# Softmax division moved ahead of the transposes, q and k chunks in a PSUM bank of their own, attention and MLP in one block

## The chip, the cores and the metric

The kernel runs on one core of one Trainium2 chip. The metric is the device time of one execution in microseconds (us). A core has five engines that run their own instruction streams and meet at semaphores: PE (matrix products and transpositions), DVE, ACT and POOL (elementwise work), and SP, which here only issues DMAs. PE writes to PSUM, which has eight banks; the other engines read it from there.

## The reference, cut to what matters

Eight sequences of 256 tokens, 512 wide, in float32. A transformer layer with 16 heads of 32 comes first: self-attention, cross-attention to a context, an MLP. A style step on the result follows, which the change does not touch.

```python
scores = einsum('bhqd,bhkd->bhqk', q, k) / sqrt(32)
scores = scores * mask - 10000.0 * (1.0 - mask)
probs  = softmax(scores)                    # exp, then divided by the row's sum
attn   = einsum('bhqk,bhkd->bhqd', probs, v)
h = h + attention(layernorm(h)) @ w_ao      # self, then the same with the context
h = h + gelu(layernorm(h) @ w1 + b1) @ w2 + b2
```

## The kernel before

Products of full precision are made of three passes: every operand x is held as a rounded half `x_hi` and a rest `x_lo = x - x_hi`, and a product is hi·hi + lo·hi + hi·lo. So behind each tensor that becomes an operand stand a "round" (ACT or POOL) and a "split" (DVE, two inputs).

`attention_phase` runs 16 steps, g = 0 to 15: the eight sequences with self-attention, then the eight with cross-attention (which also rounds and splits the context). A step has eight slots, u = 0 to 7, one pair of heads each. The order is written out by hand, and each engine runs its share of a slot in program order. In slot u, PE makes the scores of pair u (L757, four matmuls), transposes the probabilities of pair u-2 (L769, `turn_probs`; in slots 0 and 1 these are pairs 6 and 7 of the step before), and, spread over the slots, weighs v with the probabilities for a group of two pairs (L790), projects the output of the step before (`project_o`, L686 with 512 columns, slot 5), transposes the next step's normalised x (`turn_x`, L695, slot 1) and projects the next step's q and k in four chunks of two tiles (`project_qk`, L686 with 256 columns, slots 3, 4, 6, 7) and its v (at the end of slot 7).

DVE masks the scores of pair u: one 128x1024 operation from PSUM (L559), then four 128x256 operations with two SBUF inputs that add the mask and take the row maximum (L570). ACT copies the transposed probabilities (L428), makes the four exps of pair u with their sums (L418), scales the transposed x (`scale_y`, L389, slot 1) and rounds q and k (L408). POOL rounds x (`round_y`, L294), the context (L303) and the attention output (`round_cx`, L319), and adds the bias row to the residual (`bias_res`, L308, once a step at its end, as soon as SP has loaded the residual, L184). SP's queue holds, in each step, 24 DMAs that lay q and k out by heads (L169, `stack`), then the store of a finished step and that load.

The exps are not divided by their sums at first. For each group of two pairs DVE takes the reciprocals (L577), spreads them over the head's columns (L581), PE transposes them (L779) into bank `ps_r`, ACT copies them (L435), and DVE multiplies the weighed v with them (L591, `scale_cx`); POOL and DVE then round and split the whole output (L319, `split_cx`). All four q and k chunks, turn_x, v and the output projection share the two banks `ps_p`, one tile to a bank, with a wait for the split (L527) of the tile that was there.

`mlp_phase` is a block of its own behind a barrier: it loads x and the weights through a two-chunk stage, rounds and splits eight chunks of w1 and w2 (L1038, L1082), normalises (L1099) and transposes x, and only then begins with the first `hidden` product (L1171).

## Time and profile before

| | us |
|---|---|
| median of three runs | 1976.3 (1975.76 to 1980.47) |
| profiled execution | 1973.59, of which span 1971.8 |
| busy: PE, DVE, ACT, POOL | 1648.4, 1223.2, 993.4, 315.0 |
| first scores of step 1, 7, 9, 15 | 86.72, 371.04, 482.27, 770.58 |
| last output projection of attention ends | 820.80 |
| first hidden product of the MLP | 856.24 |
| MLP ends, style step | about 1206, then to the end |

The span is what the trace covers; times below are counted from its start. A step is read from the first scores on PE (L757) to the next step's. Idle time in brackets behind a row is that of its engine just before it, with what ended it.

### The profile page before, as it was taken

The page shows a single profiled execution, that of the slowest core. Times are in us where ns is not written, and L with a number is a line of the kernel's source. Part 1 is how long each engine was busy: PE and PEld are TensorE (multiplying, and loading weights), DVE is VectorE, ACT ScalarE, POOL GpSimd, SP SyncE. Part 2 cuts the span into 40 slices and gives each one's busy share as a digit, 9 for nine tenths or more (in the row PEclk, how much of TensorE's full clock was granted, in tenths as well). Part 3 has the DMA queues.
Part 4 walks back from the last instruction along what each step waited for, and adds up shares of the span by engine and source line. Part 5 has one row for each costly group of instructions (what it writes and reads, how often), then busy time and mean ns, then how long its engine had stood idle before and what let it go on. Part 6 is the DMA issues. An engine that isn't in the chain of part 4 may idle for free. (4 is left out here: it accounts for less than half of the span.)

```text
span 1971.8 us, 32886 instructions
## 1 busy us (share of the span) xinstructions
PE 1648.4 (84%) x11072; PEld 1120.0 (57%) x11072; DVE 1223.2 (62%) x2391; ACT 993.4 (50%) x2099; POOL 315.0 (16%) x333
## 2 busy tenths in 40 slices
PE   5888889788888889559999999179888888888984
PEld 4777777677777777458888888142232332322320
DVE  5777777778777777352222221177687877777852
ACT  3766666656666666341211111015566665566664
POOL 3011111111111111121212221000110211202102
PEclk9999999999999999779999999559899988899986
DMA  6344434644444443241100000535445634455311
GB/s 198 75 96 99 106 96 107 166 112 122 115 117 115 118 111 86 91 150 34 43 33 32 32 22 22 152 103 122 102 105 132 151 85 127 132 117 119 89 35 44
DMA packets 138364, 192.83 MB, mean 98 GB/s; under 512 B 20252, under 2 KB 72100, under 8 KB 138244
## 3 DMA queue, kind: packets, MB, share of 16 engines
q1 hardware_dynamic: 136228, 184.98, 36.4%
q0 software_dynamic: 2016, 6.29, 1.1%
q8 instruction: 70, 1.15, 0.3%
q14 instruction: 50, 0.41, 0.1%
HBM read 89.56 MB, written 42.47 MB: 67 GB/s over the span
## 5 line engine op out<-in xcount | busy, mean ns | idle before, releaser
L1781 DVE TENSOR_REDUCE style_mx<-style_ps_a 128x2 f32<-128x1024 f32 x256 | 305.0, 1218 | 46.4 <-PE style_ps_a L1985 46.2
L1659 ACT ACTIVATE style_probs<-style_ps_s 128x1024 f32<-128x1024 f32 x256 | 261.3, 1021 | 132.8 <-PE style_ps_s L2009 132.6
L418 ACT ACTIVATE attn_sc<-attn_sc,attn_neg_max 128x256 f32<-128x256 f32 x512 | 254.2, 501 | 65.9 <-DVE attn_neg_max L570 64.6
L570 DVE CUSTOM_DVE_ANT_0 attn_sc<-attn_sc,attn_mask_add 128x256 f32<-128x256 f32 x512 | 210.3, 466 | 18.4 <-DVE attn_sc L559 0.2
L1111 DVE TENSOR_TENSOR mlp_g_lo<-mlp_g,mlp_g_hi 128x512 fp32r<-128x512 f32 x64 | 50.1, 783 | 270.9 <-POOL mlp_g_hi L1007 270.9
L428 ACT ACTIVATE attn_probs_t<-attn_ps_t 128x1024 f32<-128x1024 f32 x128 | 130.8, 1022 | 163.0 <-PE attn_ps_t L769 162.8
L2009 PEld LDWEIGHTS style_ps_s<-style_q_stack,style_k_stack 51*128 51x128 f32 x512 | 50.8, 195 | 284.8 <-ACT style_probs L1659 246.3
L559 DVE TENSOR_TENSOR attn_sc<-attn_ps_s,attn_mask_mul 128x1024 f32<-128x1024 f32 x128 | 155.6, 1216 | 84.0 <-PE attn_ps_s L757 61.3
L1056 ACT ACTIVATE mlp_g<-mlp_ps_h,mlp_b_col 128x256 f32<-128x256 f32 x128 | 53.7, 471 | 294.7 <-PE mlp_ps_h L1171 294.7
L2009 PE MATMUL style_ps_s<-style_q_stack,style_k_stack 51*128 51x512 f32 x512 | 137.0, 532 | 67.5 <-ACT style_probs L1659 58.4
L1171 PE MATMUL mlp_ps_h<-mlp_y_hi,mlp_w_hi 128*128 128x256 f32 x512 | 145.4, 284 | 21.2 <-DVE mlp_y_lo L1105 21.2
L769 PE MATMUL attn_ps_t<-attn_ident,attn_sc 128*128 128x128 f32 x1024 | 137.8, 279 | 17.1 <-ACT attn_probs_t L428 17.1
L2028 PE MATMUL style_ps_m<-style_probs,style_vv 128*32 128x512 f32 x1024 | 148.9, 656 | 0.0
L2028 PE MATMUL style_ps_d<-style_probs,style_ones 128*32 128x512 f32 x1024 | 146.3, 645 | 0.0
L1171 PE MATMUL mlp_ps_h<-mlp_y_hi,mlp_w_lo 128*128 128x256 f32 x512 | 144.6, 282 | 0.0
L1171 PE MATMUL mlp_ps_h<-mlp_y_lo,mlp_w_hi 128*128 128x256 f32 x512 | 144.2, 282 | 0.0
L686 PE MATMUL attn_ps_p<-attn_y_hi,attn_w_hi 128*128 128x256 f32 x384 | 115.7, 301 | 27.6 <-ACT attn_x_ln L397 13.8
L1985 PE MATMUL style_ps_a<-style_k_stack,style_q_stack 49*128 49x512 f32 x512 | 113.6, 440 | 26.0 <-DMA style_k_stack<-style_qk_rows 16.5
L769 PEld LDWEIGHTS attn_ps_t<-attn_ident,attn_sc 128*128 128x128 f32 x1024 | 118.8, 144 | 19.8 <-issue 19.7
L1171 PEld LDWEIGHTS mlp_ps_h<-mlp_y_hi,mlp_w_hi 128*128 128x128 f32 x512 | 98.1, 192 | 24.0 <-issue 21.6
L686 PE MATMUL attn_ps_p<-attn_y_hi,attn_w_lo 128*128 128x256 f32 x384 | 111.5, 290 | 0.0
L686 PE MATMUL attn_ps_p<-attn_y_lo,attn_w_hi 128*128 128x256 f32 x384 | 111.0, 289 | 0.0
(175 smaller groups left out, 3563.5 us busy)
## 6 DMA issues: line engine op xcount, KB each, us to landing
attn_q_stack<-attn_qk_hi SPq DMA_DIRECT2D x256, 64.0 KB, 2.1
style_qk_rows<-style_qk_hi SPq DMA_DIRECT2D x32, 512.0 KB, 2.8
attn_k_stack<-attn_qk_hi SPq DMA_DIRECT2D x240, 64.0 KB, 2.0
style_q_stack<-style_qk_rows SPq DMA_DIRECT2D x32, 384.0 KB, 6.6
style_k_stack<-style_qk_rows SPq DMA_DIRECT2D x32, 384.0 KB, 9.0
attn_q_stack<-attn_qk_lo SPq DMA_DIRECT2D x128, 64.0 KB, 2.0
x<-attn_x_res SPq DMA_DIRECT2D x16, 512.0 KB, 3.0
mlp_stage<-in_w SPq DMA_DIRECT2D x8, 1024.0 KB, 5.3
```

The source lines that it names most:

```text
L418: nc.scalar.activation(sc[:, u % NS, h, t, :], sc[:, u % NS, h, t, :], ACT.Exp, bias=neg_max[:, u % NS, h, t:t + 1], scale=-1.0, accum_out ...
L428: nc.scalar.activation(probs_t[:, grp % 2, 2 * (u % 2):2 * (u % 2) + 2, :, :], ps_t[:, :, :, :], ACT.Copy).then_inc(probs_made, 1)
L559: nc.vector.tensor_tensor(sc[:, s, :, :, :].rearrange("p h t k -> p h (t k)"), ps_s[:, :, :, :].rearrange("p h t k -> p h (t k)"), mask_mu ...
L570: nc.vector.tensor_tensor_reduce(out=sc[:, s, h, t, :], in0=sc[:, s, h, t, :], in1=mask_add[:, t, :], scale=-1.0, scalar=3e38, op0=ALU.add ...
L686: ins = nc.tensor.matmul(out, l_slice(lhs[a], k), r_slice(rhs[w], k), start=(n == 0), stop=(n == 3 * steps - 1))
L769: ins = nc.tensor.transpose(ps_t[:, h, k, t * P:t * P + P], sc[:, u % NS, h, t, k * P:k * P + P], ident[:, :])
L1171: ins = nc.tensor.matmul(ps_h[:, m % 2, i, :], w[:, k, col:col + P], a[:, par, k, :], start=(n == 0), stop=(n == 3 * KT - 1))
L1659: nc.scalar.activation(probs[:, hg % 2, 2 * m:2 * m + 2, i, :], ps_s[:, :, :], ACT.Exp, scale=SCALE).then_inc(exped, 1)
L1781: nc.vector.tensor_reduce(mx[:, 2 * (m % 2) + i, m // 2 % 4::4], ps_a[:, half_of(b, key), :, :], axis=AX.X, op=ALU.max).then_inc(turn_read, 1)
L1985: ins = nc.tensor.matmul(ps_a[:, half_of(b, key), e, :], q_stack[64 * e:64 * e + K_SCORE, p, j, t * P:t * P + P], k_stack[64 * e:64 * e + ...
L2009: ins = nc.tensor.matmul(ps_s[:, e, :], k_stack[64 * e:64 * e + K_MAX, par, j, col:col + P], q_stack[64 * e:64 * e + K_MAX, par, j, :], st ...
L2028: ins = nc.tensor.matmul((ps_m, ps_d)[is_sum][2 * D * h:2 * D * h + 2 * D, :], lhs, probs[:, hg % 2, h, i, :], start=(half == 0 and i == 0 ...
```

## The change: what it does

Three things are changed.

First, the probabilities are divided by their sums before they are transposed: as soon as the exps of a pair are made, DVE takes that pair's reciprocals (128x4), and POOL multiplies the four 128x256 tiles of exps in place with them (`norm_probs`). PE's transposes wait for that, where they waited for the exps. The spreading, transposing and copying of the reciprocals, the multiplication of the output and its rounding on POOL are gone; ACT rounds each group of the output from PSUM and DVE splits it from there.

Second, the bank that held the transposed reciprocals holds q and k chunks 0 and 3 (`ps_q`); chunks 1 and 2 stand in the two `ps_p` banks, one chunk to a bank. A chunk is rounded and split when both tiles are there, and no product waits inside a chunk.

Third, attention and MLP are sections of one block with tiles that share memory. SP and POOL load the MLP's constants, x and weights during attention's last step, ACT and DVE round and split four weight chunks there, PE transposes the first x in slot 1 and makes the first three hidden products between attention's last pairs.

The loads of the second layer's weights on POOL are also issued at other places, and POOL's work in a step is put in slots. The core of the diff:

```diff
+        def qk_tile(c, i):
+
+            return ps_q[:, i, :] if c in (0, 3) else ps_p4[:, 2 * (c - 1) + i, :]
...
+        mlp.load_x(sp, 0)
         step(G - 2, (1, 1, 1), more=False)
         step(G - 1, (1, 1, 1), last=True, more=False)
+        sp.wait_ge(scored, PAIRS * G)
+        mlp.load_w(sp, 4)
+        mlp.load_w(sp, 5)
+        mlp.load_x(sp, 1)
+        sp.wait_ge(o_summed, NT * G)
...
-                def round_cx(g, first=False):
-                    n_cx_made = counted_to(pool, GROUPS * g + GROUPS)
-                    n_o_summed = counted_to(pool, NT * g)
+        def norm_probs(g, u):
+            n_recip_made = counted_to(pool, PAIRS * g + u + 1)
             pool.wait_ge(ident_made, 1)
-                    pool.wait_ge(cx_made, n_cx_made)
-                    if not first:
-                        pool.wait_ge(o_summed, n_o_summed)
-                    nc.gpsimd.tensor_scalar(cx_hi[:, :, :], cx[:, :, :], 1.0, 0.0, ALU.mult, ALU.add
-                                            ).then_inc(cx_hi_made, 1)
+            pool.wait_ge(recip_made, n_recip_made)
+            for i in range(4):
+                h, t = i // 2, i % 2
+                ins = nc.gpsimd.tensor_scalar(sc[:, u % NS, h, t, :], sc[:, u % NS, h, t, :],
+                                              recip[:, u % NS, h, t:t + 1], 0.0, ALU.mult, ALU.add)
+            ins.then_inc(normed, 1)
...
         def step(g, cross_next=False, first=False, last=False, more=True):
-                    if not last:
+            for u in range(PAIRS):
+                if u > 0:
+                    norm_probs(g, u - 1)
+                elif not first:
+                    norm_probs(g - 1, PAIRS - 1)
+                if u == 1:
+                    if last:
+                        mlp.round_y(pool, 0, 0)
+                    else:
                         round_y(g + 1)
-                        if cross_next:
+                if u == 3 and cross_next and not last:
                     round_c(g + 1)
-                    if not first:
-                        round_cx(g - 1, isinstance(g, int) and g == 1)
+                if u == 6:
+                    if more:
+                        make_rstd(g + 2)
+                    elif not last:
+                        mlp.make_rstd(pool, 0)
                     if isinstance(g, int) and g == B:
                         load_w(3)
+                    if isinstance(g, int) and g == B - 2:
+                        load_w(0)
+                if u == 7 and not first:
+                    if isinstance(g, int) and g == B:
                         pool.wait_ge(rows_loaded[1], 2 * DMA)
-                    if more:
-                        make_rstd(g + 2)
-                    if not first:
                     bias_res(g)
...
+        pool.wait_ge(v_summed, NT * G)
+        mlp.load_w(nc.gpsimd, 0)
+        mlp.load_w(nc.gpsimd, 1)
+        mlp.load_w(nc.gpsimd, 2)
+        pool.wait_ge(stacked[0], stacked_by(G - 1))
+        pool.wait_ge(stacked[1], stacked_by(G - 1))
+        mlp.load_w(nc.gpsimd, 3)
         step(G - 1, True, last=True, more=False)
-                round_cx(G - 1)
+        norm_probs(G - 1, PAIRS - 1)
+        mlp.round_g(pool, 0, 0)
...
-                def copy_recip(g, grp):
...
+        def round_cx(g, grp, par):
+            act.wait_ge(pv_summed, GROUPS * g + grp + 1)
+            if grp == 0 and not (isinstance(g, int) and g < 2):
+                act.wait_ge(o_summed, NT * (g - 1))
...
+                if last and u == 1:
+                    mlp.scale_y(act, 0)
+                if last and 2 <= u < 6:
+                    mlp.round_w(act, u - 2)
...
-                def scale_cx(g, grp, first=False):
...
+        def recips(g, u):
+            dve.wait_ge(exped, 4 * (PAIRS * g + u + 1))
+            nc.vector.reciprocal(recip[:, u % NS, :, :], sums[:, u % NS, :, :]).then_inc(recip_made, 1)
+
+        def split_cx(g, grp, par):
+            dve.wait_ge(cx_hi_made, GROUPS * g + grp + 1)
+            nc.vector.tensor_tensor(cx_lo[:, par, grp, :], ps_c[:, 0:S], cx_hi[:, par, grp, :].bitcast(F32),
                                     ALU.subtract).then_inc(cx_lo_made, 1)
                 mask_scores(g, u, first, a)
+                if u > 0:
+                    recips(g, u - 1)
+                elif not first:
+                    recips(g - 1, PAIRS - 1)
...
+                if last and u == 2:
+                    mlp.split_y(dve, 0, 0)
+                if last and 3 <= u < 7:
+                    mlp.split_w(dve, u - 3)
...
-                        if a:
-                            pe.wait_ge(c_copied, 2 * (g - B) + 2)
+                if not (isinstance(g, int) and g == 0):
+                    pe.wait_ge(qk_lo_made, NQK * g)
+            if c == 3:
+                pe.wait_ge(qk_lo_made, NQK * g + 2)
...
-                        if c > 0:
-                            pe.wait_ge(qk_lo_made, NQK * g + 2 * c - 1 + i)
...
-                        pe.wait_ge(qk_lo_made, NQK * g + NQK - 1 + j)
+                pe.wait_ge(qk_lo_made, NQK * g + 4 + 2 * j)
...
-                    pe.wait_ge(exped, 4 * (PAIRS * g + u) + 4)
+            pe.wait_ge(normed, PAIRS * g + u + 1)
...
+                if u == 1 and last:
+                    pe.wait_ge(v_made, NT * G)
+                    mlp.turn_x(pe, 0)
...
+        turn_probs(G - 1, PAIRS - 2)
+        weigh_v(G - 1, GROUPS - 2, 1)
+        pe.wait_ge(multiplied, PAIRS * G)
+        mlp.hidden(pe, 0, 0, 0)
+        turn_probs(G - 1, PAIRS - 1)
+        mlp.hidden(pe, 0, 1, 0)
+        weigh_v(G - 1, GROUPS - 1, 1)
+        mlp.hidden(pe, 0, 2, 0)
```

POOL's order in the loop of self steps. `attn_y_hi` is round_y, `attn_cx_hi` round_cx, `attn_rstd` the next norm's deviation, `attn_x_res` the residual. Before:

```order
L294 TENSOR_SCALAR attn_y_hi<-attn_x_ln 128x1024
L43 ISA
L319 TENSOR_SCALAR attn_cx_hi<-attn_cx 128x1024
L43 ISA
L281 TENSOR_SCALAR attn_rstd<-attn_mean_var 128x2
L283 REGISTER_ALU
L284 TENSOR_TENSOR attn_rstd<-attn_rstd,attn_neg_half 128x2
L307 ISA
L308 TENSOR_TENSOR attn_x_res<-attn_x_res,attn_bo_row 128x1024
```

In the changed kernel, with the division of a pair (`attn_sc`, L342) in each slot (three slots in the middle are left out):

```order
L342 TENSOR_SCALAR attn_sc<-attn_sc,attn_recip 128x256 x4
L43 ISA
L342 TENSOR_SCALAR attn_sc<-attn_sc,attn_recip 128x256 x4
L43 ISA
L318 TENSOR_SCALAR attn_y_hi<-attn_x_ln 128x1024
...
L43 REGISTER_ALU
L342 TENSOR_SCALAR attn_sc<-attn_sc,attn_recip 128x256 x4
L43 ISA
L305 TENSOR_SCALAR attn_rstd<-attn_mean_var 128x2
L307 REGISTER_ALU
L308 TENSOR_TENSOR attn_rstd<-attn_rstd,attn_neg_half 128x2
L43 REGISTER_ALU
L342 TENSOR_SCALAR attn_sc<-attn_sc,attn_recip 128x256 x4
L331 ISA
L332 TENSOR_TENSOR attn_x_res<-attn_x_res,attn_bo_row 128x1024
```

The rounding of x comes behind two pairs' divisions; the output's rounding is gone; the residual's bias stands behind pair 6's division and ahead of pair 7's, which is the first row of the loop.

POOL between the last two steps in the changed kernel (names in brackets: the semaphores that a row waits for; `mlp_w_raw` are raw chunks of w1, `attn_stacked` counts q and k laid out by heads):

```order
L332 TENSOR_TENSOR attn_x_res<-attn_x_res,attn_bo_row 128x1024 [waits attn_res_loaded]
L983 DMA mlp_w_raw_90<-in_w 128x4x512 [waits attn_v_summed]
L983 DMA mlp_w_raw_91<-in_w 128x4x512
L983 DMA mlp_w_raw_92<-in_w 128x4x512
L983 DMA mlp_w_raw_93<-in_w 128x4x512 [waits attn_stacked1,attn_stacked0]
L342 TENSOR_SCALAR attn_sc<-attn_sc,attn_recip 128x256 [waits attn_recip_made,attn_ident_made]
L342 TENSOR_SCALAR attn_sc<-attn_sc,attn_recip 128x256 x3
L342 TENSOR_SCALAR attn_sc<-attn_sc,attn_recip 128x256 [waits attn_recip_made,attn_ident_made]
L342 TENSOR_SCALAR attn_sc<-attn_sc,attn_recip 128x256 x3
L1030 TENSOR_SCALAR mlp_y_hi_116<-mlp_y 128x1024 [waits attn_v_summed,mlp_y_made,attn_ident_made]
```

The four loads, the last of them with a wait for the last step's stacks, stand between the residual's bias of step 14 and the division of that step's pair 7.

## Rows read from the trace of the kernel before

**Rows 1.** Windows: us, PE, PEld, DVE, ACT, POOL busy, PEclk, DMA share, GB/s

```profile
229.37:276.75 47.38, 41.84 (x322) 35.03 (x320) 35.91 (x104) 30.38 (x88) 5.58 (x5) 1.00 0.42 100
579.28:627.48 48.20, 42.47 (x329) 35.86 (x328) 38.17 (x107) 31.33 (x90) 7.51 (x6) 1.00 0.46 116
770.58:820.80 50.22, 39.81 (x269) 29.34 (x267) 31.59 (x95) 27.61 (x80) 6.84 (x4) 0.86 0.19 50
```

**Rows 2.** Timeline of PE, self step 4: start, us, what, [idle before <- releaser]

```profile
229.37 0.64 PE L757 MATMUL attn_ps_s<-attn_k_stack,attn_q_stack 96*128 96x256 f32 x4
234.74 1.09 PE L695 MATMUL attn_ps_p<-attn_ident,attn_x_ln 128*128 128x128 f32 x8 [1.10 <-DVE attn_v L537]
241.30 1.06 PE L769 MATMUL attn_ps_t<-attn_ident,attn_sc 128*128 128x128 f32 x8 [1.00 <-ACT attn_probs_t L428]
243.14 0.39 PE L686 MATMUL attn_ps_p<-attn_y_hi,attn_w_hi 128*128 128x256 f32 x1 [0.78 <-DVE attn_y_lo L513]
247.48 0.38 PE L779 MATMUL attn_ps_r<-attn_ident,attn_recip_b 128*128 128x128 f32 x2
253.60 0.50 PE L686 MATMUL attn_ps_p<-attn_wo_hi,attn_cx_hi 128*128 128x512 f32 x1 [0.33 <-DVE attn_qk_lo L527]
271.02 0.50 PE L686 MATMUL attn_ps_p<-attn_w_hi,attn_y_hi 128*128 128x512 f32 x1 [1.69 <-DVE attn_qk_lo L527]
276.75 0.64 PE L757 MATMUL attn_ps_s<-attn_k_stack,attn_q_stack 96*128 96x256 f32 x4
```

**Rows 3.** Timeline of PE in a cross step, and of ACT in step 7

```profile
594.20 0.38 PE L686 MATMUL attn_ps_p<-attn_y_hi,attn_w_hi 128*128 128x256 f32 x1 [1.66 <-ACT attn_x_ln L397]
380.27 1.91 ACT L382 ACTIVATE attn_w_hi<-attn_w_raw 128x2048 fp32r<-128x2048 f32 x1 [4.25 <-DMA attn_w_raw<-in_w_qkv]
```

**Rows 4.** Timeline of POOL: bias_res at the starts of steps 4 and 5

```profile
229.70 2.37 POOL L308 TENSOR_TENSOR attn_x_res<-attn_x_res,attn_bo_row 128x1024 f32<-128x1024 f32 x1 [17.41 <-DMA attn_x_res<-in_x]
276.80 2.37 POOL L308 TENSOR_TENSOR attn_x_res<-attn_x_res,attn_bo_row 128x1024 f32<-128x1024 f32 x1 [17.13 <-DMA attn_x_res<-in_x]
```

**Rows 5.** Timeline of DVE around those two, and at round_y

```profile
230.14 1.23 DVE L559 TENSOR_TENSOR attn_sc<-attn_ps_s,attn_mask_mul 128x1024 f32<-128x1024 f32 x1 [6.16 <-PE attn_ps_s L757]
231.51 0.85 DVE L570 CUSTOM_DVE_ANT_0 attn_sc<-attn_sc,attn_mask_add 128x256 f32<-128x256 f32 x1
240.69 1.25 DVE L570 CUSTOM_DVE_ANT_0 attn_sc<-attn_sc,attn_mask_add 128x256 f32<-128x256 f32 x1
241.87 1.21 DVE L513 TENSOR_TENSOR attn_y_lo<-attn_x_ln,attn_y_hi 128x1024 fp32r<-128x1024 f32 x1
278.89 0.56 DVE L570 CUSTOM_DVE_ANT_0 attn_sc<-attn_sc,attn_mask_add 128x256 f32<-128x256 f32 x1
```

**Rows 6.** Groups by line and shape, POOL

```profile
L1007 POOL TENSOR_SCALAR mlp_g_hi<-mlp_g 128x512 fp32r<-128x512 f32 x64 | 41.9, 654 | 274.7 <-ACT mlp_g L1056 232.1 <-issue 42.6
L294 POOL TENSOR_SCALAR attn_y_hi<-attn_x_ln 128x1024 fp32r<-128x1024 f32 x16 | 17.6, 1101 | 155.9 <-ACT attn_x_ln L389 124.8 <-issue 31.0
```

**Rows 7.** Timeline of ACT, slot 1 of step 4

```profile
236.35 0.51 ACT L418 ACTIVATE attn_sc<-attn_sc,attn_neg_max 128x256 f32<-128x256 f32 x1 [0.70 <-DVE attn_neg_max L570]
238.34 1.91 ACT L389 ACTIVATE attn_x_ln<-attn_ps_p,attn_lnb,attn_lns 128x256 f32<-128x256 f32 x4
```

**Rows 8.** Timeline of SP's queue: first stack DMA and load_res; last k stack

```profile
253.61 2.52 SPq L169 DMA_DIRECT2D attn_q_stack<-attn_qk_hi  x4
272.55 0.39 SPq L184 DMA_DIRECT2D attn_x_res<-in_x  x1
780.33 2.51 SPq L169 DMA_DIRECT2D attn_k_stack<-attn_qk_lo  x4
```

**Rows 9.** Timeline of PE and a DVE group: where the MLP begins

```profile
856.24 0.55 PE L1171 MATMUL mlp_ps_h<-mlp_y_hi,mlp_w_hi 128*128 128x256 f32 x1 [21.18 <-DVE mlp_y_lo L1105]
885.84 1.85 PE L1156 MATMUL mlp_ps_x<-mlp_ident,mlp_x_ln 128*128 128x128 f32 x8 [4.32 <-DVE mlp_x_ln L1099]
L1082 DVE TENSOR_TENSOR mlp_w_lo<-mlp_stage,mlp_w_hi 128x2048 fp32r<-128x2048 f32 x8 | 18.2, 2290 | 15.8 <-ACT mlp_w_hi L1038 15.8
```

More of the change, by code:

```diff
@@ new lines, in gelus, with scalar, step @@
+    def gelus(act, b, m):
+        act.wait_ge(h_summed, M * b + m + 1)
+        if isinstance(b, int) and b == 0 and m < 2:
+            act.wait_ge(attn.pv_summed, attn.groups * (attn.steps - 1))
+        else:
+            act.wait_ge(g_lo_made, M * b + m - 1)
+        for i in range(2):
+            nc.scalar.activation(g[:, m % 2, i, :], ps_h[:, m % 2, i, :], ACT.Gelu_apprx_tanh,
+                                 bias=b1_col[:, 2 * m + i:2 * m + i + 1]).then_inc(g_made, 1)
+    def scalar(act):
+        def step(b, first=False, last=False):
+            for m in range(M):
+                if not (first and m == 0):
+                    gelus(act, b, m)
+                if first and m < 4:
+                    round_w(act, 4 + m)
+                if m == 5 and not last:
+                    scale_y(act, b + 1)
+        step(0, first=True)
+        with act.Fori(1, B - 1) as b:
+            step(b)
+        step(B - 1, last=True)
```

1761 lines of the change are left out of this document (869 added, 892 removed).

## The prediction

> **What bounds the kernel now.** I read the windows first: in a self step of 47.38 us and a cross step of 48.20 PE is busy 41.8 and 42.5, the others less [rows 1]. So a step costs PE's work plus the places where PE waits. The timeline of PE shows where they are [rows 2]: at the start of a step, up to the first q/k chunk, and once at its end. From the step's first scores at 229.37 to the first chunk at 243.14 are 13.77 us, with waits of 1.10, 1.00 and 0.78 among others; from there to the next step's scores at 276.75 are 33.61, in which the waits that end on another engine are 0.33 at the output projection and 1.69 ahead of v. So a step has two parts: a head that is a chain over all engines, and a body that is PE's. The head's chain in slot 1: PE transposes pair 7, then x; ACT makes pair 1's exps and scales y from 238.34 for 1.91 [rows 7]; POOL rounds y; DVE splits it from 241.87 for 1.21 [rows 5], and PE starts the chunk 0.06 later. In a cross step the chunk stands at 594.20, 14.92 after that step's start at 579.28, with a wait of 1.66 for ACT [rows 1, 3]. Behind attention PE does nothing for the MLP from 820.80 to 856.24, 35.44 us [rows 1, 9].
>
> **The lock between POOL and DVE.** The timelines of POOL and DVE are read together [rows 4, 5]. bias_res begins at 229.70 and takes 2.37, to 232.07; DVE's masking from PSUM begins at 230.14 and takes its usual 1.23; the following addition, with two inputs in SBUF, begins at 231.51 and takes 0.85. A step later bias_res begins 0.05 instead of 0.33 after the scores, and that addition takes 0.56. Round_y blocks one for 1.25 at 240.69. So the two-input operation waits for a POOL operation that is under way, and the one from PSUM does not. The Trainium skill's "SBUF — State Buffer", section "Who interferes with whom", states it as a lock that whoever issues first holds for the whole instruction, between a DVE instruction with two SBUF inputs and a GpSimd one that reads SBUF; the trace agrees (0.85 against 0.56 as bias_res ends later). By that rule alone every division on POOL could block four additions; that is a rival below, and its price is taken from rows.
>
> **Part 1, the division on POOL.** Its operation is not in the trace. The nearest rows are POOL's one-input operation at 512 columns, 0.654, and at 1024, 1.101 [rows 6]: 0.87 ns a column, so 0.43 at 256 columns; four make 1.7 a pair. Bounds: 0.25 each (a quarter of 1.101, with no fixed part), 1.1 a pair; 0.65 each, 2.6 a pair. I take 1.7. In slots 3 to 7 a division begins behind the mask of the next pair, and the next thing on DVE with two SBUF inputs is at least a 1.23 masking further on; slots there are 5 us or more. It is hidden. In the head it is not, because pair 7's division can only begin when DVE has masked the new step's pair 0. Counted from the step's first scores: masking 0.77 to 3.55, reciprocals to 3.8, division of pair 7 to 5.5, its transposes (1.06 [rows 2]) to 6.5, x's transposes to 7.5 (in before 6.5: 234.74 plus 1.09), ACT's copy to 7.5, exps of pair 1 (four at 0.49 spacing) to 9.5, scale_y to 11.4, round_y to 12.5. Then split_y (1.21) and the division of pair 1 (1.7) contend, both over by about 15.4; pair 1's transposes stand on PE ahead of the chunk. First chunk at about 16.3: 2.5 later than 13.77, and 1.3 later than 14.92 (the cross head is long for another reason, which the later start partly covers).
>
> In the body, PE loses the transposes of reciprocals (0.38 a group at 247.48 [rows 2], a little of it under its neighbours; two of the four groups lie in the body, I take 0.62), and gains a wait of about 0.7 at pair 3's transposes, whose division stands behind round_y and the late pairs. In a cross step the rounded context stands behind two more divisions, another 0.7. What DVE and ACT save (the spread, the product, the copy) lies off PE's path, but for the head, where the sum above has it.
>
> **Part 2, the banks.** v's wait of 1.69 is for the split of the chunk just before it, which now lies in another bank; it goes, and with it the 0.3 at the output projection. Next late is DVE's split of chunk 2, long done. Self body: 33.61 - 1.69 - 0.33 - 0.62 + 0.75 = 31.7, 1.9 less. Cross body: 33.28 (579.28 + 48.20 less 594.20) to 32.4, 0.9 less.
>
> **What the shorter body triggers.** bias_res's time is set by SP's queue, not by PE: stacks begin at 253.61, right behind the second chunk's split, and the residual's load at 272.55 stands behind 24 of them and a store [rows 8]. It starts 23.2 us after that split; the next step's scores now come only about 21.2 after it. So bias_res moves from 0.05 to 0.33 behind the scores to about 2.0, and the four additions of pair 0 start at 2.14: they wait for most of its 2.37. I take 2.2 a step, against 0.2 to 0.5 in rows 5. This delays the division of pair 7 and all that follows in the head. Its bounds: 0 (the load is earlier or the scores later by 2) and 2.4.
>
> Per step: self +2.5 + 2.2 - 1.9 = +2.8; cross +1.3 + 2.2 - 0.9 = +2.6. Six self steps (1 to 6) give 16.8, six cross steps (9 to 14) 15.9. In steps 7 and 8 the second layer's weights are earlier, so that ACT's wait of 4.25 [rows 3] goes, but the splits collide with divisions: together I take +1.5. Step 0 takes 0. Attention: +34.
>
> **Part 3, one block.** From step 15's scores at 770.58 to the first hidden product are 85.66 us [rows 1, 9]. Now x is normalised and four weight chunks are split by then. But POOL's queue: the fourth load waits for the last stacks, and pair 7 of step 14 is divided behind it. The last of them are issued from 780.33 for 2.51, to 782.84, 12.3 after the scores; with landing and the later splits I take 15.4. Pair 7 is divided at about 17.5, and PE, which has its transposes next, is in slot 2 at about 20.5 instead of 7.5: 13 lost. Four splits of 2.29 [rows 9] on DVE in slots 3 to 6 contend with divisions; I take 8 of their 9.2. Attention's 50.22 + 13 + 8 = 71 puts the MLP's start 14.7 earlier than 85.66. The wait of 4.32 at 885.84 (x of the second sequence) shrinks by perhaps 1.7, as its load no longer stands behind weights [rows 9]. MLP: -16.4. Bounds: -40 (35.44 + 4.32, no lost time) and 0 (POOL's wait and the splits eat all).
>
> **Sum.** 34.2 - 16.4 = +17.8 on the profiled execution's 1973.59: 1991.4, or 1991. It lies 2.7 under the median of 1976.3, within what runs differ by; I add nothing.
>
> **Rivals.** *No collision, short division.* If bias_res falls before 0.5 or behind 3.6, the 2.2 goes in 14 steps: 34 - 31 = +3, with the MLP's -16: 1960; with the whole gap gone (-40) 1937. For it: the collision hangs on a difference of 2 us between two long chains. Against: the trace shows bias_res coming with the scores in every step. *POOL the bound.* At 0.65 an operation each of the three pairs on the head's chain (7, 0 and 1) costs 0.9 more, some 2.7 a step, over 14 steps 38: 2028. It decides from about 0.55 an operation, or if by the rule of the section named above operations take turns in each slot. For it: a single round_y in slot 2 blocks an addition for 1.25 [rows 5]. Against: six of eight pairs have slots of 5 us. *The fusion doesn't overlap.* POOL's wait and the splits cost all of 35 us: +34, 2008. For it: 12.3 is the least that POOL can wait. Against: 35 us is much.
>
> **Chances.** Forecast 0.40 (1978 to 2002), no collision 0.34 (1937 to 1965), no overlap 0.13 (2002 to 2015), POOL the bound 0.12 (2015 to 2040), else 0.01. A range of 1942 to 2026 leaves out a few hundredths below and about one tenth above; the likeliest case's own is 1978 to 2002. A measurement of this kernel tells 0.3%, 6 us, from no change: faster (under 1970) 0.35, the same (1970 to 1982; the forecast's low end) 0.12, slower 0.53.
>
> **What would show it.** Divisions of 0.43 on POOL; first chunk 16 to 18.5 behind a step's first scores; no wait ahead of v; bias_res beginning about 2 behind the scores with an addition of 1.5 or more next to it; steps of 50 and 51; in step 15 a wait of PE of over 10 us for pair 7's division; the first hidden product about 71 behind step 15's scores. The prediction is wrong if steps stay at or under 47.4, or if the gap before the MLP closes without that wait.

## The result, and the profile after

The changed kernel takes 2051.53 us in the median of four runs (2041.61 to 2059.21) against 1976.03 of the kernel before: ratio 1.0385, 95% interval 1.0339 to 1.0431. The direction was forecast, the size was not: 1991 was named with a range up to 2026. The profiled execution took 2059.21, with a span of 2057.4, 85.6 more than before's span. Where those 85.6 lie (from the first scores of each step on PE's timeline, and from the MLP's last product):

| stretch | before | after | difference | forecast |
|---|---|---|---|---|
| up to step 0's scores | 38.69 | 36.53 | -2.2 | 0 |
| step 0 | 48.03 | 53.96 | +5.9 | 0 |
| steps 1 to 6 (self) | 284.32 | 318.21 | +33.9 | +16.8 |
| steps 7 and 8 | 111.23 | 119.79 | +8.6 | +1.5 |
| steps 9 to 14 (cross) | 288.31 | 320.36 | +32.1 | +15.9 |
| step 15's scores to the MLP's last product | 464.00 | 464.12 | +0.1 | -16.4 |
| behind it, code unchanged | 737.24 | 744.47 | +7.2 | 0 |

The last row carries no weight: the same stretch took 731 to 750 in the profiles of the experiments, whose code is the same there. The MLP's last product ends at 1234.6 in the kernel before, not at the 1206 of the table of times above.

The windows of one self step, one cross step and the first part of step 15 in the changed kernel (columns as in [rows 1]) show PEclk at 0.91, 0.94 and 0.68, where the kernel before had 1.00, 1.00 and 0.86 [rows 1]. PEclk is the mean granted clock, as a share of the full 2.4 GHz:

```profile
248.57:302.66 54.09, 44.42 (x313) 38.32 (x312) 34.71 (x103) 30.36 (x88) 20.05 (x36) 0.91 0.37 90
637.42:690.20 52.78, 43.93 (x322) 37.84 (x321) 36.68 (x106) 31.33 (x90) 21.55 (x37) 0.94 0.41 106
848.85:902.39 53.54, 25.97 (x154) 20.53 (x152) 27.32 (x69) 27.73 (x65) 22.26 (x30) 0.68 0.37 109
```

PE's timeline of that self step, step 4 (lines 797, 809, 735 and 726 are 757, 769, 695 and 686 of before) answers to [rows 2]:

```profile
248.57 0.64 PE L797 MATMUL attn_ps_s<-attn_k_stack,attn_q_stack 96*128 96x256 f32 x4
249.05 1.04 PE L809 MATMUL attn_ps_t<-attn_ident,attn_sc 128*128 128x128 f32 x8
...
256.38 1.97 PE L809 MATMUL attn_ps_t<-attn_ident,attn_sc 128*128 128x128 f32 x8 [4.62 <-POOL attn_sc L342]
258.14 1.78 PE L735 MATMUL attn_ps_p<-attn_ident,attn_x_ln 128*128 128x128 f32 x8
...
267.31 1.97 PE L809 MATMUL attn_ps_t<-attn_ident,attn_sc 128*128 128x128 f32 x8 [4.17 <-POOL attn_sc L342]
268.94 0.56 PE L726 MATMUL attn_ps_q<-attn_y_hi,attn_w_hi 128*128 128x256 f32 x1
...
273.80 0.64 PE L797 MATMUL attn_ps_s<-attn_k_stack,attn_q_stack 96*128 96x256 f32 x4
...
302.66 0.64 PE L797 MATMUL attn_ps_s<-attn_k_stack,attn_q_stack 96*128 96x256 f32 x4
```

The reader is to see two waits of over 4 us for the division, and that the eight transposes behind each take 1.97 where the same eight take 1.04 without a wait: half the clock. The granted clock of those transposes is 0.50, the lower of PE's two levels (1.2 GHz), and so is that of the chunk until 273.13. The first chunk behind them lasts from 268.94 to 273.80, 4.86, where before it lasted from 243.14 to 246.12. The wait of 1.69 ahead of v is gone. Step 4 is the longest of the six self steps: pair 7's transposes take 1.86 to 1.97 in all of them, but the chunk is slowed in part in the others (3.5 to 4.8).

POOL's and DVE's timelines of the same head, which answer to [rows 4, 5] (L332 is bias_res, L342 the division, L607 and L618 the masking, L625 the reciprocals, L318 and L561 round_y and split_y):

```profile
250.54 2.35 POOL L332 TENSOR_TENSOR attn_x_res<-attn_x_res,attn_bo_row 128x1024 f32<-128x1024 f32 x1 [4.10 <-DMA attn_x_res<-in_x]
254.48 1.84 POOL L342 TENSOR_SCALAR attn_sc<-attn_sc,attn_recip 128x256 f32<-128x256 f32 x4 [1.59 <-DVE attn_recip L625]
258.49 1.84 POOL L342 TENSOR_SCALAR attn_sc<-attn_sc,attn_recip 128x256 f32<-128x256 f32 x4 [2.17 <-DVE attn_recip L625]
263.33 1.05 POOL L318 TENSOR_SCALAR attn_y_hi<-attn_x_ln 128x1024 fp32r<-128x1024 f32 x1 [3.00 <-issue]
264.35 2.91 POOL L342 TENSOR_SCALAR attn_sc<-attn_sc,attn_recip 128x256 f32<-128x256 f32 x4
```

```profile
250.72 2.46 DVE L618 CUSTOM_DVE_ANT_0 attn_sc<-attn_sc,attn_mask_add 128x256 f32<-128x256 f32 x1
253.11 0.41 DVE L618 CUSTOM_DVE_ANT_0 attn_sc<-attn_sc,attn_mask_add 128x256 f32<-128x256 f32 x1
...
254.14 0.17 DVE L625 RECIPROCAL attn_recip<-attn_sums 128x4 f32<-128x4 f32 x1
...
264.41 1.23 DVE L561 TENSOR_TENSOR attn_y_lo<-attn_x_ln,attn_y_hi 128x1024 fp32r<-128x1024 f32 x1 [0.96 <-POOL attn_y_hi L318]
```

bias_res begins 1.97 behind the scores, and the first addition, 0.18 later, takes 2.46 instead of 0.41: 2.05 lost, where 2.2 was forecast. A pair's division takes 1.84 (0.46 an operation; 0.43 forecast), or 2.91 where split_y holds it up. (In these traces DVE and ACT read PSUM; POOL works on SBUF alone.)

In step 15 (PE, then POOL), and where the MLP waits for the second sequence's x (PE, POOL, SP), which answer to [rows 9]:

```profile
872.00 1.97 PE L809 MATMUL attn_ps_t<-attn_ident,attn_sc 128*128 128x128 f32 x8 [19.96 <-POOL attn_sc L342]
...
919.43 0.58 PE L1202 MATMUL mlp_ps_h<-mlp_y_hi,mlp_w_hi 128*128 128x256 f32 x1
...
961.51 1.73 PE L1184 MATMUL mlp_ps_x<-attn_ident,mlp_x_ln 128*128 128x128 f32 x7 [10.49 <-DVE mlp_x_ln L1135]
```

```profile
869.33 0.75 POOL L983 DMA_DIRECT2D mlp_w_raw<-in_w  x1 [14.70 <-DMA attn_k_stack<-attn_qk_lo]
870.11 3.65 POOL L342 TENSOR_SCALAR attn_sc<-attn_sc,attn_recip 128x256 f32<-128x256 f32 x8
...
952.70 2.34 POOL L1054 TENSOR_TENSOR mlp_x_res<-mlp_x_res,mlp_b_row 128x1024 f32<-128x1024 f32 x1 [18.06 <-DMA mlp_b_row<-in_b]
```

```profile
949.57 0.34 SPq L991 DMA_DIRECT2D mlp_b_row<-in_b  x1
```

POOL stands 14.70 for the last stacks, as feared, and PE 19.96 for the division behind that. The first hidden product comes 70.6 behind step 15's scores (71 was forecast), but attention's last projection now comes after it (its end is 88.2 behind those scores; before, 50.2), and a new wait of 10.49 stands where 4.32 stood.

### The profile page after: what moved, and what is told of

Same layout as the page of the kernel before. It is cut to its first block and busy times, and to the rows that moved or that the text cites. A ratio compares the mean times of both kernels' runs of the same rounds, so it can differ in the third digit from the quotient of the medians.

```text
span 2057.4 us, 32813 instructions
## 1 busy us (share of the span) xinstructions
PE 1675.9 (81%) x10944; PEld 1159.1 (56%) x10944; DVE 1200.9 (58%) x2375; ACT 992.5 (48%) x2099; POOL 557.5 (27%) x830
## 3 DMA queue, kind: packets, MB, share of 16 engines
q0 software_dynamic: 3104, 10.49, 1.7%
q8 instruction: 69, 1.13, 0.2%
## 5 line engine op out<-in xcount | busy, mean ns | idle before, releaser
L342 POOL TENSOR_SCALAR attn_sc<-attn_sc,attn_recip 128x256 f32<-128x256 f32 x512 | 267.1, 540 | 405.6 <-DVE attn_recip L625 405.5
L809 PE MATMUL attn_ps_t<-attn_ident,attn_sc 128*128 128x128 f32 x1024 | 167.0, 317 | 169.7 <-POOL attn_sc L342 169.4
L809 PEld LDWEIGHTS attn_ps_t<-attn_ident,attn_sc 128*128 128x128 f32 x1024 | 138.2, 163 | 182.3 <-POOL attn_sc L342 181.8
L618 DVE CUSTOM_DVE_ANT_0 attn_sc<-attn_sc,attn_mask_add 128x256 f32<-128x256 f32 x512 | 220.3, 485 | 19.4 <-DVE attn_sc L607 1.6
L607 DVE TENSOR_TENSOR attn_sc<-attn_ps_s,attn_mask_mul 128x1024 f32<-128x1024 f32 x128 | 155.8, 1217 | 102.2 <-PE attn_ps_s L797 85.0
L1042 POOL TENSOR_SCALAR mlp_g_hi<-mlp_g 128x512 fp32r<-128x512 f32 x64 | 41.1, 642 | 262.2 <-ACT mlp_g L1098 218.4
L797 PE MATMUL attn_ps_s<-attn_k_stack,attn_q_stack 96*128 96x256 f32 x512 | 93.5, 308 | 13.3 <-DVE attn_sc L607 12.7
L1216 PE MATMUL mlp_ps_o<-mlp_w_hi,mlp_g_hi 128*128 128x512 f32 x256 | 100.8, 394 | 0.0
```

The lines of the kernel that those rows point to most:

```text
L342: ins = nc.gpsimd.tensor_scalar(sc[:, u % NS, h, t, :], sc[:, u % NS, h, t, :], recip[:, u % NS, h, t:t + 1], 0.0, ALU.mult, ALU.add)
L607: nc.vector.tensor_tensor(sc[:, s, :, :, :].rearrange("p h t k -> p h (t k)"), ps_s[:, :, :, :].rearrange("p h t k -> p h (t k)"), mask_mu ...
L618: nc.vector.tensor_tensor_reduce(out=sc[:, s, h, t, :], in0=sc[:, s, h, t, :], in1=mask_add[:, t, :], scale=-1.0, scalar=3e38, op0=ALU.add ...
L809: ins = nc.tensor.transpose(ps_t[:, h, k, t * P:t * P + P], sc[:, u % NS, h, t, k * P:k * P + P], ident[:, :])
```

## The experiments

Theory: the steps are longer by the late division in their head; its lateness is the collision with bias_res, its place behind the masking, and the clock that PE loses in the two waits. Rivals: the division's length in every slot, the new banks, the fusion's tail. Every time below has beside it the ratio to the kernel before, run on the same chip, with its interval; the changed kernel's is 1.0385.

**The collision alone.** POOL adds the bias in slot 3 of the next step (the second layer's row is loaded behind it).

```diff
+                if u == 3 and late_bias:
...
+                    bias_res(g - 1)
...
-                if u == 7 and not first:
...
+                if u == 7 and last:
                     bias_res(g)
```

> Edit: POOL adds the residual's bias of a step in slot 3 of the next step, two slots before it is used, instead of at the step's end. Theory (the bias addition collides with the masking of pair 0, 2.05 us a step, and PE, made to wait 4.6 us, falls to the half clock): the first addition after the scores takes 0.4 instead of 2.46, PE's wait for pair 7's division falls from 4.6 to about 2.5, the step from 53.0 to 50.9 or less if the clock also stays up; whole kernel 30 to 60 us less than the changed kernel's 2051, so 1990 to 2020. Rival (the collision is absorbed elsewhere, and the division's length alone sets the head): steps stay within 0.5 us of 53, time about 2050.

Measured: 2037.77, 1.0329 (1.0282 to 1.0376). Self steps 1 to 6 average 51.0 instead of 53.0. DVE and PE in step 4:

```profile
246.91 0.43 DVE L624 CUSTOM_DVE_ANT_0 attn_sc<-attn_sc,attn_mask_add 128x256 f32<-128x256 f32 x1
```

```profile
250.54 1.97 PE L815 MATMUL attn_ps_t<-attn_ident,attn_sc 128*128 128x128 f32 x8 [2.58 <-POOL attn_sc L343]
```

The addition is free, PE's wait falls by 2.04, the step by as much, and the clock still falls. In cross steps the bias now stands ahead of the rounding of the context: PE waits up to 3.6 for the split behind that, and steps 9 to 14 average 53.0 (53.4 in the changed kernel). The collision is shown, at its 2 us; the whole falls 14 us, under what was expected.

**The division's place.** As above, and pair 7's reciprocals ahead of the masking of pair 0.

```diff
+                if u == 0 and not first:
+                    recips(g - 1, PAIRS - 1)
                 mask_scores(g, u, first, a)
                 if u > 0:
                     recips(g, u - 1)
-                elif not first:
-                    recips(g - 1, PAIRS - 1)
```

> Edit: as e1_bias_later, and DVE takes pair 7's reciprocals ahead of the masking of the next step's pair 0, not behind it. Theory: the division of pair 7 then runs under the end of the step before, PE has no wait for it in slot 1; the first q/k chunk starts about 14 to 15 us behind the step's first scores instead of 20.4; steps about 46 to 48; time 1945 to 1980. Rival (the division is late in every slot, so that the wait moves to pair 0 or 1 at the same size): the chunk still starts 18 us or later, steps over 50, time over 2010.

Measured: 2023.93, 1.0252 (1.021 to 1.0293). Self steps are 47.7 to 49.4, cross steps still 52.2 to 55.2. POOL and PE in the head of step 4, which begins at 237.01:

```profile
237.70 1.84 POOL L343 TENSOR_SCALAR attn_sc<-attn_sc,attn_recip 128x256 f32<-128x256 f32 x4 [2.83 <-DVE attn_recip L631]
245.06 1.84 POOL L343 TENSOR_SCALAR attn_sc<-attn_sc,attn_recip 128x256 f32<-128x256 f32 x4 [5.52 <-DVE attn_recip L631]
```

```profile
246.96 1.33 PE L815 MATMUL attn_ps_t<-attn_ident,attn_sc 128*128 128x128 f32 x5 [2.98 <-POOL attn_sc L343]
```

The wait for pair 7 is gone, and one of 2.98 for pair 0 stands in its place: the rival's part. The first chunk comes 15.9 behind the scores (14 to 15 expected), and self steps average 48.2, near the theory. The whole did not follow, for the cross steps stayed long: in step 10 PE waits 2.51 for the split of the context, whose rounding stands on POOL behind the bias that was moved there, and 2.01 for the next pair's division.

**The clock.** The changed kernel, with useless transposes in its two waits.

```diff
+        def fill(n, g):
+            pe.wait_ge(qk_lo_made, NQK * g + NQK)
+            for i in range(n):
+                nc.tensor.transpose(ps_q[:, i % 2, 0:P], ident[:, :], ident[:, :])
...
+                if u == 1 and not first and not last:
+                    fill(32, g)
+                if u == 3 and not first and not last:
+                    fill(28, g)
```

> Edit: the changed kernel, with PE making 32 and 28 transposes of the identity, which nobody reads, into the free bank in slots 1 and 3 while it waits for the divisions. Theory (part of the loss is PE's clock, which falls to half after those waits; the transposes and the first chunk behind them then take 1.97 and 4.9 instead of 1.04 and 3.0): the clock stays at full, the transposes take 1.04, the chunk 3.0, a step 49.5 to 50 instead of 53.0, time about 2000 to 2010. Rival (the chain of waits alone sets the head): steps and time unchanged, 53 and 2051.

Measured: 2024.2, 1.0264 (1.0237 to 1.0292): more work on PE, and 27 us less. The window and PE's timeline of step 4:

```profile
242.61:293.31 50.70, 46.71 (x373) 40.54 (x372) 34.86 (x103) 30.49 (x88) 20.18 (x36) 1.00 0.41 97
```

```profile
245.64 3.66 PE L831 MATMUL attn_ps_q<-attn_ident 128*128 128x128 f32 x32
250.58 1.09 PE L809 MATMUL attn_ps_t<-attn_ident,attn_sc 128*128 128x128 f32 x8 [1.28 <-POOL attn_sc L342]
...
260.65 1.09 PE L809 MATMUL attn_ps_t<-attn_ident,attn_sc 128*128 128x128 f32 x8 [0.24 <-POOL attn_sc L342]
261.50 0.37 PE L726 MATMUL attn_ps_q<-attn_y_hi,attn_w_hi 128*128 128x256 f32 x1
```

PEclk is 1.00, the transposes take 1.09, the chunk 3.0 (to 264.45). Self steps 1 to 6 average 50.6 and cross steps 9 to 14 51.8, that is 2.4 and 1.6 less. The prediction's own steps were 50.2 and 50.7: with the clock kept, the self steps come out almost as forecast. The time is still 14 over the range expected, which nothing here explains, but the clock is shown as a missing term. The Trainium skill's "TensorE: Matmul & The Clock Gate", Part 1, calls the slow clock the resting state, from which activity releases it; the trace agrees, 0.91 without and 1.00 with work that nobody needs.

**No division.** The transposes wait for the exps, POOL does nothing for them.

```diff
-            pe.wait_ge(normed, PAIRS * g + u + 1)
+            pe.wait_ge(exped, 4 * (PAIRS * g + u) + 4)
```

> Edit: the changed kernel without the division: POOL does not multiply the probabilities and PE's transposes wait for the exps; what is left out is the division by the sums. Theory (the whole loss of the steps comes from the wait for the division, the other edits shorten a step): steps about 46.5 to 47.5, first chunk about 14 to 15 us behind the first scores, time about 1955 to 1975. Rival (the banks or the new order of round and split cost as well): steps of 49 or more, time over 1990.

Measured: 1939.35, 0.9839 (0.9811 to 0.9866), steps 1 to 6 of 47.1 and 9 to 14 of 47.9, step 0 of 46.92, steps 7 and 8 together 104.7. All that the changed kernel loses goes with the division and the waits for it, 112 us of 2051. What is left is 1.6% under the kernel before, which still divides, so that this is not what the other edits gain by themselves. Nor does it lie in the steps: self steps 1 to 6 and cross steps 9 to 14 are 0.3 and 0.2 under before's, and 20 us of the difference lie in the tail (444.1 from step 15's scores to the MLP's last product). The steps are as expected, the whole 16 under its range.

**POOL's wait in step 15.** The fourth load and its waits stand in slot 3 of the last step.

```diff
-        pool.wait_ge(stacked[0], stacked_by(G - 1))
-        pool.wait_ge(stacked[1], stacked_by(G - 1))
-        mlp.load_w(nc.gpsimd, 3)
...
+                if u == 3 and last:
+                    pool.wait_ge(stacked[0], stacked_by(G - 1))
+                    pool.wait_ge(stacked[1], stacked_by(G - 1))
+                    mlp.load_w(nc.gpsimd, 3)
```

> Edit: the changed kernel, with POOL's wait for the last stacks and the fourth w1 load behind it moved from between the last two steps to slot 3 of the last step. Theory (that wait holds pair 7's division and so PE for 20 us in slot 1 of step 15): PE's wait there falls from 19.96 to about 4.6, the MLP ends some 14 us earlier, time about 2037. Rival (the time is lost later anyway, because weights, splits or the second sequence's x are late): the MLP ends within 4 us of where it did, time about 2050.

Measured: 2043.19, 1.0332 (1.0302 to 1.0362). PE in slot 1 of step 15, which begins at 853.11:

```profile
860.58 1.97 PE L810 MATMUL attn_ps_t<-attn_ident,attn_sc 128*128 128x128 f32 x8 [4.27 <-POOL attn_sc L342]
```

From step 15's scores to the MLP's last product 444.8 instead of 464.1: 19.3 less, over the 14 expected. The medians differ by 8, and the intervals meet; step 15's scores came 4.3 later in this profile, with the same code ahead of them. The first hidden product stands 52.85 behind the scores.

**One block or two.** Attention as changed without the MLP's parts, then the barrier and the MLP's block of before.

```diff
-    mlp = mlp_section(nc, sems, attn, x2, x3, w1, w2, b1, b2, ln3_s, ln3_b)
...
+    mlp_phase(nc, x2, x3, w1, w2, b1, b2, ln3_s, ln3_b)
```

> Edit: the changed kernel's attention without anything of the MLP in it, then the barrier and the MLP's block of the kernel before. Theory (the fusion gave nothing net, as the wait of POOL for the last stacks and the divisions between the splits took what the gap of 35 us gave): from step 15's scores to the MLP's last product within 5 us of the 464 that both kernels have; steps as in the changed kernel, time 2045 to 2060. Rival (the fusion gains some 15 us as forecast, and something else in the tail is slower): time 2065 or more.

Measured: 2064.52, 1.0448 (1.0414 to 1.0481). The stretch took 469.1, 5.0 over both kernels. So the fusion gained something, 5 in the profile and 13 by the medians, whose intervals overlap: between the theory (nothing net) and the rival (15), and not decided. Beside before the stretch shows nothing, because step 15 itself has the late divisions. Against the run with POOL's wait moved (444.8) the fusion is worth 24 in this stretch of the profiles.

**The banks back.** All chunks in the shared banks, with the waits of before.

```diff
-            return ps_q[:, i, :] if c in (0, 3) else ps_p4[:, 2 * (c - 1) + i, :]
+            return ps_p[:, i, 0:S]
...
+                if c > 0:
+                    pe.wait_ge(qk_lo_made, NQK * g + 2 * c - 1 + i)
```

> Edit: the changed kernel with all four q and k chunks back in the two shared banks, one tile to a bank, with the waits of the kernel before between tiles, ahead of v and in the rounds and splits. Theory (the banks save about 2 us in a step's body, and give it back, because the next step's scores then come 2 us earlier against the residual's bias and its collision costs that much): bias_res begins within 0.5 us of the scores again, the first addition behind it takes under 1 us instead of 2.46, v waits 1.7 again, steps within 0.8 of 53.0, time 2040 to 2060. Rival (the banks are a gain of their own): steps of 54.5 to 55.5, time about 2080.

Measured: 2049.1, 1.0369 (1.0339 to 1.0399), the changed kernel's time; self steps 1 to 6 average 52.2. POOL, DVE and PE in step 4, whose scores begin at 248.04:

```profile
248.56 2.37 POOL L332 TENSOR_TENSOR attn_x_res<-attn_x_res,attn_bo_row 128x1024 f32<-128x1024 f32 x1 [4.99 <-DMA attn_x_res<-in_x]
```

```profile
250.19 1.03 DVE L618 CUSTOM_DVE_ANT_0 attn_sc<-attn_sc,attn_mask_add 128x256 f32<-128x256 f32 x1
```

```profile
294.50 0.50 PE L726 MATMUL attn_ps_p<-attn_w_hi,attn_y_hi 128*128 128x512 f32 x1 [1.50 <-DVE attn_qk_lo L575]
```

The wait ahead of v is back at 1.50, and bias_res is back at 0.52 behind the scores, with an addition of 1.03: what the banks save is given back by the collision that the saving causes.

**No division and a late bias.** The two edits together.

```diff
+                if u == 3 and late_bias:
...
+                    bias_res(g - 1)
...
+            pe.wait_ge(exped, 4 * (PAIRS * g + u) + 4)
```

> Edit: e4_nodiv and e1_bias_later together: the division by the sums is left out, and the residual's bias is added in slot 3 of the next step. Theory (without the division the banks save their 2 us a step, and in e4_nodiv the collision of the bias addition took them back): steps of 44.5 to 45.5 instead of 47.4, time 1905 to 1920. Rival (the collision is absorbed when there is no division behind it): steps of 47, time about 1939.

Measured: 1951.86, 0.988 (0.9855 to 0.9905): 12 more than without the late bias. Both guesses missed, and POOL and DVE say why:

```profile
237.00 1.05 POOL L319 TENSOR_SCALAR attn_y_hi<-attn_x_ln 128x1024 fp32r<-128x1024 f32 x1 [26.00 <-ACT attn_x_ln L433]
238.01 2.35 POOL L333 TENSOR_TENSOR attn_x_res<-attn_x_res,attn_bo_row 128x1024 f32<-128x1024 f32 x1
```

```profile
238.08 3.36 DVE L562 TENSOR_TENSOR attn_y_lo<-attn_x_ln,attn_y_hi 128x1024 fp32r<-128x1024 f32 x1 [0.87 <-POOL attn_y_hi L319]
```

Nothing stands on POOL ahead of the bias now, so it starts right behind round_y, 0.07 ahead of split_y, which waits it out: 3.36 instead of 1.21 on the chain to the first chunk. The edit did not remove the collision but moved it. So what the banks save with no collision is left unmeasured as a whole; the step's body shows it (below).

**Everything early.** Reciprocals ahead of the masking in every slot, round_y behind pair 1's division, the bias and the fourth load in slot 4.

```diff
-                mask_scores(g, u, first, a)
                 if u > 0:
                     recips(g, u - 1)
                 elif not first:
                     recips(g - 1, PAIRS - 1)
+                mask_scores(g, u, first, a)
```

> Edit: all of it at once: in every slot DVE takes the reciprocals ahead of the next pair's masking; POOL rounds x behind the division of pair 1 instead of ahead of it; the residual's bias is added in slot 4 of the next step; the fourth w1 load waits for the stacks in slot 4 of the last step. Theory (the division was late because of its place, and not because of its length): no wait of PE for a division over 1 us, the clock stays at full, steps of 45 to 46.5 (self) and 46 to 48 (cross), time 1930 to 1955, under the 1972 to 1976 of the kernel before. Rival (the additions of the maskings now run with the divisions and block each other): steps of 48 or more, time over 1975.

Measured: 1996.91, 1.009 (1.0062 to 1.0118). The head is mended, its first chunk 14.2 behind the scores, but steps 1 to 14 are 50.8 and more, save one (46.72, step 1, which has no late bias). PE, POOL, DVE and ACT in the body of a cross step:

```profile
636.96 0.49 PE L733 MATMUL attn_ps_p<-attn_wo_hi,attn_cx_hi 128*128 128x512 f32 x1 [4.18 <-DVE attn_qk_lo L582]
```

```profile
631.48 2.51 POOL L333 TENSOR_TENSOR attn_x_res<-attn_x_res,attn_bo_row 128x1024 f32<-128x1024 f32 x1
```

```profile
631.72 2.56 DVE L625 CUSTOM_DVE_ANT_0 attn_sc<-attn_sc,attn_mask_add 128x256 f32<-128x256 f32 x1
635.95 0.88 DVE L582 SCALAR_TENSOR_TENSOR attn_qk_lo<-attn_ps_p,attn_bqk,attn_qk_hi 128x256 fp32r<-128x256 f32 x2 [1.67 <-ACT attn_qk_hi L458]
```

```profile
634.32 0.51 ACT L465 ACTIVATE attn_sc<-attn_sc,attn_neg_max 128x256 f32<-128x256 f32 x1 [1.79 <-DVE attn_neg_max L625]
```

The bias addition collides once more, now in slot 4. It begins 0.24 ahead of the masking's last addition, which takes 2.56 instead of 0.41; ACT's last exp waits 1.79 for that, the rounding of the chunk stands behind the exp, and the split, for which PE waits 4.18, behind the rounding. The divisions run beside the additions as well: 2.28 a pair in 110 of 128 pairs, against 1.84 in most pairs of the changed kernel. That is the rival's lock, with the bias as well as with the divisions, and its numbers (steps of 48 or more, over 1975); the edit that follows was expected on another reading, that DVE stood for exps, which these rows do not show.

**Early in the head alone**, behind the masking elsewhere, and the MLP's row b2 loaded early.

```diff
+                if u in (1, 2):
+                    recips(g, u - 1)
+                elif u == 0 and not first:
+                    recips(g - 1, PAIRS - 1)
                 mask_scores(g, u, first, a)
-                if u > 0:
+                if u > 2:
                     recips(g, u - 1)
-                elif not first:
-                    recips(g - 1, PAIRS - 1)
```

> Edit: as e6_early, but DVE takes the reciprocals ahead of the masking only for the three pairs of a step's head (7, 0 and 1) and behind it in the other slots; and the row b2 of the MLP is loaded before the last store. Theory (in e6_early DVE stood in the later slots and waited for exps, so that the splits of q and k came late and PE waited 4.18 for one; the head itself was mended): first chunk about 14 us behind the first scores, no wait over 1.5 in the body, steps of 46 to 47.5, time 1925 to 1950. Rival (the lock between divisions and maskings holds the body back wherever the reciprocals stand): steps of 49 or more, time over 1975.

Measured: 1965.62, 0.996 (0.9938 to 0.9981), a little under the kernel before, and 16 over the range expected. PE in step 4's head:

```profile
247.05 1.87 PE L819 MATMUL attn_ps_t<-attn_ident,attn_sc 128*128 128x128 f32 x8 [0.61 <-ACT attn_probs_t L476]
249.55 0.58 PE L736 MATMUL attn_ps_q<-attn_y_hi,attn_w_hi 128*128 128x256 f32 x1 [0.63 <-DVE attn_y_lo L569]
```

The first chunk stands 14.45 behind the scores, at half clock again in this step. The steps are still no shorter than before's: 47.8 on average against 47.4 (self), 50.2 against 48.1 (cross), and step 15 begins at 786.0 instead of 770.6. The gain is the tail's: 440.1 from there to the MLP's last product instead of 464.0.

**The row b2 alone**, in the changed kernel.

```diff
         mlp.load_x(sp, 1)
+        mlp.load_b2(sp)
```

> Edit: the changed kernel, with the MLP's row b2 loaded behind the second sequence's x and not behind the wait for attention's last store. Theory (the bias addition of the MLP stands on POOL ahead of the roundings and of the second x's deviation, and waits 18 us for that row, which is why PE waits 10.49 for the second x): that wait of PE falls under 5, time 5 to 8 us less than 2051. Rival (the second x is late for its load or for the weight splits on DVE): the wait stays over 9, time unchanged.

Measured: 2045.43, 1.0356 (1.0332 to 1.038); PE's wait:

```profile
951.08 1.94 PE L1187 MATMUL mlp_ps_x<-attn_ident,mlp_x_ln 128*128 128x128 f32 x8 [4.88 <-DVE mlp_x_ln L1138]
```

The wait of 10.49 was for the row's load, which stood on SP behind attention's last store; 456.1 from step 15's scores instead of 464.1. The 6 us in the medians agree, but lie within the intervals.

**Early, and the clock kept**: the kernel with early reciprocals in the head alone, with 7, 5 and 3 idle transposes in its short waits.

```diff
+                if u == 3 and not first and not last:
+                    fill(5, g)
                 scores(g, u, first)
...
+                        fill(7, g)
                     turn_x(g + 1)
...
+                    fill(3, g)
```

> Edit: e9_head_early with 7, 5 and 3 transposes of the identity, which nobody reads, on PE in slot 1 (ahead of x's transposes) and slot 3 (ahead of the scores and of the first chunk) of each step. Theory (in e9_head_early waits of about 1 us each in the head still let PE's clock fall, so that pair 1's transposes take 1.87 and the first chunk 4.9 instead of 1.04 and 3.0): both at the full clock's size, steps 1.5 to 2.5 shorter, 45.5 to 46.5 (self) and 47 to 48.5 (cross), time 1935 to 1950. Rival (the head is bound by the chain over DVE, ACT and POOL, which the clock does not touch, or the added work delays it): steps within 0.5 of those of e9_head_early, time 1960 to 1972.

Measured: 1961.17, 0.9935 (0.9914 to 0.9957), the fastest that computes everything. The window and a row of step 4:

```profile
232.40:279.77 47.37, 42.70 (x329) 35.72 (x327) 34.45 (x104) 30.45 (x88) 21.95 (x40) 1.00 0.43 104
```

```profile
246.93 0.38 PE L736 MATMUL attn_ps_q<-attn_y_hi,attn_w_hi 128*128 128x256 f32 x1 [1.12 <-DVE attn_y_lo L569]
```

The clock is full in this step, but self steps fell by only 0.5 on average (47.8 to 47.3 over steps 1 to 6) and cross steps by nothing: what the clock gave became waits of the chain, as the rival had it. Its interval overlaps with that of the run without the transposes.

## Why the prediction was wrong, point by point

Of the 68 us between the forecast 1991.4 and the profile's 2059.2, 33 lie in steps 1 to 6 and 9 to 14, 16.5 in the MLP, 13 in steps 0, 7 and 8, and 5 in the two outer stretches, which carry no weight.

- **The head.** In the self step shown, the first chunk was forecast 18.5 behind the scores (16.3 and 2.2) and came at 20.37. The places of the chain are right: division of pair 7 over at 7.75 (7.7 forecast), PE freed at 7.81. Split_y and the division of pair 1 were forecast over 2.9 behind round_y, and were. What was left out is that PE's work behind a long wait runs at half clock: 0.9 for pair 7's transposes, on the chain through ACT's copy, and 0.8 for pair 1's. With the clock kept by useless transposes, the chunk came at 18.89.
- **The body.** 33.72 measured, 31.7 forecast. The chunk at half clock is 1.9 of it (4.86 against 2.98), so the rest is 31.8, and with the clock kept the whole body took 31.81: the terms of the banks and of the reciprocals' transposes add up to what was measured. The wait for pair 3 was 0.89 (0.75 forecast).
- **The collision.** Forecast 2.0 behind the scores and 2.2 us; measured 1.97 and 2.05, and undone alone it gave 2.0 a self step.
- **The failed step** is the sum of the head: "2.5 later than 13.77" priced the two waits as time that PE stands, and PE's work behind them at the durations of rows without a wait (pair 7's transposes at the 1.06 of [rows 2], where they took 1.97; the chunk within the body at the 2.98 of before, where it took up to 4.86). The clock's fall, worth 2.4 a self and 1.6 a cross step by the run with useless transposes, was in no term, no bound and no rival. Over twelve steps it makes 24 of the 33 us by which steps 1 to 6 and 9 to 14 passed the forecast (66.0 against 32.7). The rest, 0.4 a self and 1.1 a cross step, was not tested apart, and its cause stays open.
- **Steps 0, 7 and 8.** Step 0 was costed at nothing and has late divisions too (5.9; PE waits 2.69, 2.67 and 2.97 for them); in steps 7 and 8 the sum was +1.5 and they gave +8.6. Both vanish without the division (46.9 and 104.7).
- **The MLP.** Forecast -16.4, measured +0.1, the second step that failed. POOL's wait was seen, but the last stacks had landed 20.5 behind the scores and not 15.4, and undoing the wait gave 19.3 where 13 was forecast. That the first hidden product stood at 70.6 where 71 was named is luck: the wait was 5 to 6 too small in the sum, and the 8 for the splits about as much too large (without the wait the product stands at 52.85, 2.6 over attention's 50.22). Two more things were missed: attention's last projection stands behind the first hidden products there, so that "the MLP's start" was no longer the end of attention; and a load moved behind the last store made a new wait of 10.49, where the 4.32 was to shrink.
- **The range** ended at 2026 with no bound or rival for PE's own speed behind the waits. POOL as the bound of every slot, the rival at 2028, has nearly the size by a wrong cause: its operation took 0.46, under the 0.55 from which that was to decide, and 98 of the 128 divisions took under 1.9, so that operations did not take turns in each slot.
- **A slip.** Six cross steps at +2.6 make 15.6 and not 15.9, which changes nothing here.

## What to carry to other kernels

Before a wait is put in front of PE, ask what it runs behind the wait and at which clock, and price that work from rows of both clocks. When work is moved ahead of a consumer, put its producer early enough for that consumer, but not where it will run beside an operation that it blocks: reciprocals early in every slot gave 1997, early in the head alone 1966 (there with the row b2 loaded early, worth some 6 by itself). And read a total by its stages: that last kernel is 10 us under the one before, but up to step 15's scores it is still 15 us longer, and what brought it under is the joined tail, with its two loads moved. A stage that is made shorter meets the transfers that its neighbours time by another queue: look up what will then start at the same moment.

## What the runs showed of the hardware that was not expected

Idle transposes on PE made a kernel 27 us faster: 60 more a step, made while PE waited, left the work behind the waits at full clock (1.00 for the step, against 0.91). And the clock can fall without one long wait: in the head of step 4 of the version with early reciprocals, waits of 1.13, 0.16, 0.45, 0.87 and 0.61 left pair 1's transposes at 1.87, while in the kernel before waits of 1.10, 0.54 and 1.00 ahead of the same transposes left them at 1.06. Sizes alone do not tell the two apart: in step 2 of the version with early reciprocals, waits of 0.88, 0.17, 0.45, 0.87 and 0.61 left them at 1.06 too, and what decides is not shown. The bias addition on POOL met a DVE operation with two SBUF inputs at three different places and cost it about the same each time: 2.05 for an addition at a step's start in the changed kernel, 2.15 for split_y without the division and with the bias in slot 3, 2.15 for an addition in slot 4 with early reciprocals in every slot.
